# Second edge pass of a two-layer graph kernel: x2 of edges summed feature-major, one scan of 128 rows, edges by j first

## The chip, the cores and the metric

One core of one Trainium2 chip runs the kernel. The metric is the device time in microseconds. The kernel before took 2018.41 us at the median of 3 runs (2012.19 to 2025.36).

## The reference

Two graph layers run one after the other over 100,000 nodes of 64 features and 25,000 edges sorted by destination, all float32. Every layer normalises its input first and adds its result to it.

```python
h = maximum(layernorm(x), 0)                        # rows of 64
# layer 0
score = sum(h[src] * h[dst], -1)
a = softmax of score over the edges of one dst
agg = segment_sum((h @ W_conv + b_conv)[src] * a, dst)
out = agg + relu(h @ W_res + b_res)                 # r below is the relu
x2 = x + batchnorm(out)                             # mean and variance over all nodes
# layer 1
h2 = maximum(layernorm(x2), 0)
m = gelu(gelu([h2[src], h2[dst], edge_attr] @ W_m1 + b_m1) @ W_m2 + b_m2)
boxes = segment_sum(m, dst)
c = gelu([h2, boxes] @ W_c1 + b_c1)
return x2 + gelu(c @ W_c2 + b_c2)
```

Most nodes have no incoming edge, so for them `agg` and `boxes` are zero.

## The kernel before

The kernel has two dense passes over nodes and two passes over edges. A dense pass treats every node as if it had no edges, in 49 steps of 128 x 16 nodes. An edge pass handles 49 groups of 128 x 4 = 512 edges (the last group has 106 x 4) and puts the rows of nodes that do have edges right. A group has one partition per 4 neighbouring edges (EJ = 4 slots, j); the last edge of a run of equal destinations holds the run's result and scatters it over the dense row.

*First dense pass* (0 to about 340 us): layernorm, relu, the residual product r and the batch-norm sums. Meanwhile GpSimd gathers x of both ends of every edge, and SP (the queue of most transfers) stashes them in DRAM.

*First edge pass* (about 364 to 955 us), groups from the last to the first: centre, square, score, exp; the weighted rows are transposed to features by edges (L1334) with the edges of one j written in steps of 4, so that the 512 columns stand in edge order; VectorE scans them along the columns against a mask row "same destination as the next edge" (L802); the conv product (L1345) takes as its weights the scanned columns j, j + 4, j + 8 and so on, which brings the result back to rows. The product of r (L1362), its statistics, and `agg` follow. GpSimd scatters `agg` (put_agg, L600), then gathers it for the source ends (gather_agg, L596), and SP stashes that (stash_agg).

*Second dense pass* (about 963 to 1,483 us), written feature-major: the centring product against `less_mean`, a 128 x 128 matrix (L1416), transposes (L1429), the c and the out product, and the sum with x2 transposed back (L1463).

*Second edge pass* (about 1,484 to 1,983 us). The order of work is written out by hand: each engine has a loop over pairs of groups, a = 2i and b = 2i + 1, and waits on semaphores that count finished stages. Per group:

- SP loads x, r and `agg` of the edge rows (load_edges, L505 to L507), the attributes (load_attr), and one mask row "same destination as the previous edge" broadcast to 128 partitions (load_prev), one of 8 buffers.
- VectorE scales r and the source's `agg` by the batch-norm factor (scale_r, L973, L975). TensorE transposes `agg` of the destinations to 64 x 512 (fill_transpose, L1489), VectorE scans it, which fills the value forward along a run (fill_scan, L984).
- TensorE sums x, `agg`, r and the filled values as 128 edges by 512 in PSUM (sum_edges, L1500 to L1506): three products with the identity and four with `fill_b` (65 x 128; factor and offset of the batch norm). Its weights are the filled values with a step of 4.
- VectorE subtracts the row means (edge_x2, L727, L729), ScalarE squares and keeps x2 of the destination (copy_dst_x2, L1233), VectorE inverts the deviations (L661 and its neighbours) and applies relu and factor (edge_h2).
- TensorE transposes to features (transpose_pair, L1515), ScalarE copies (copy_edge, L1228), then message1 (L1525, L1527), gelu1, message2 (L1534), gelu2 (L1245), a second scan of 64 rows that sums messages (message_scan, L1010), edge_c (L1541), gelu_c, pair_out (L1552, two groups side by side), gelu_out, pair_back (L1563, back to rows), and the final add (edge_final, L1018).
- GpSimd scatters the result (put_final, L600): four scatters of 128 rows a group.

The body that sets TensorE's order in the second edge pass begins so (p and q are the groups of the pair before, u and v of the one before that):

```python
for i in range(PAIRS + 3):
    ...
    if is_group(p):
        transpose_pair(p)
    if is_group(u):
        edge_c(u)
    if is_group(p):
        message1(p)
    ...
    if is_group(a + 2):
        sum_edges(a + 2)
```

## Time and profile before

| | |
|---|---|
| median of 3 runs | 2018.41 us |
| the profiled execution | 2012.06 us, of which the span is 2010.3 |
| mean granted clock of TensorE | 0.839 of full speed |
| TensorE busy | 1445.0 us (72% of the span) |
| VectorE busy | 1382.3 us (69%) |
| ScalarE busy | 858.4 us (43%) |
| GpSimd busy | 1076.3 us (54%) |

These shares are averages over the four passes, whose limits differ. So the table says little about one pass; the stretches of the trace in the section of rows below do. A granted clock of 1.00 there is TensorE's full rate, and a busy count stands in brackets behind each busy time.

### The profile page before, as it was taken

The numbers are of one execution on the slowest core, as the hardware profiler recorded it, in microseconds if no ns is written. First come the engines' busy times: TensorE is split into PE (matmuls) and PEld (weight loads), VectorE is DVE, ScalarE is ACT, GpSimd is POOL, SyncE is SP. The second block draws the span as 40 slices with busy tenths as digits, with TensorE's granted clock in tenths as the row PEclk, the third lists the DMA queues.
The fourth block names the chain that finished last, engine by engine and source line by source line (L and its number), as shares of the span: only waits on it lengthen the run. The fifth ranks groups of instructions, "written<-read, shape, count | busy, mean of one in ns | idle before, by whom it ended". The sixth has DMA issues, their size and how long they took to land.

```text
span 2010.3 us, 21768 instructions
## 1 busy us (share of the span) xinstructions
PE 1445.0 (72%) x6129; PEld 882.2 (44%) x6129; DVE 1382.3 (69%) x2826; ACT 858.4 (43%) x1497; POOL 1076.3 (54%) x989
## 2 busy tenths in 40 slices
PE   4465555586668610388588887887858999999994
PEld 2232332476557510277344444444434555555551
DVE  8779997676668601286677776767637787877872
ACT  4467776222222100122467776766622433334342
POOL 7777877565556777455300016666670434444346
PEclk8678887666677655577799999999988999999996
DMA  7456665566553300134245455655354333343320
GB/s 218 158 182 217 219 207 173 196 218 213 193 173 112 102 28 23 40 94 165 96 147 178 154 182 160 210 181 182 114 152 127 94 127 114 109 129 100 121 72 16
DMA packets 140545, 286.37 MB, mean 142 GB/s; under 512 B 32192, under 2 KB 49417, under 8 KB 140428
## 3 DMA queue, kind: packets, MB, share of 16 engines
q1 hardware_dynamic: 108108, 254.36, 37.3%
q0 software_dynamic: 32320, 30.62, 6.4%
q8 instruction: 52, 0.85, 0.2%
q14 instruction: 65, 0.53, 0.1%
HBM read 164.51 MB, written 121.80 MB: 142 GB/s over the span
## 4 chain that ended last, share of the span: by engine, by line
PE 43%; DVE 20%; issue 17%; another core or an unknown queue 8%; ACT 6%; POOL 3%; DMA 2%; SPq 0%; POOLq 0%; DVEq 0%; ACTq 0%
PE banks L1506 4%; DVE stat L719 4%; PE banks L1362 3%; PE banks L1345 3%; PE banks L1527 3%; PE banks L1525 2%; PE banks L1416 2%; DVE stat L727 2%; PE banks L1534 2%; PE banks L1449 2%; PE banks L1439 2%; PE banks L1541 2%; PE banks L1500 2%; PE banks L1503 2%
## 5 line engine op out<-in xcount | busy, mean ns | idle before, releaser
L596 POOL DMA_INDIRECT agg_ring<-agg_rows,edge_idx x196 | 218.3, 1114 | 330.1 <-DMA edge_agg<-agg_ring 266.3
L600 POOL DMA_INDIRECT out<-agg,put_last x196 | 205.1, 1046 | 293.3 <-DVE agg L1018 229.0
L596 POOL DMA_INDIRECT gout<-in_x,edge_idx x192 | 217.8, 1135 | 127.0 <-DMA edge_x<-gout 67.3
L596 POOL DMA_INDIRECT x_ring<-in_x,edge_idx x200 | 230.6, 1153 | 67.8 <-issue 62.5
L600 POOL DMA_INDIRECT agg_rows<-agg,put_first x196 | 203.5, 1038 | 107.4 <-issue 58.5
L1315 PE MATMUL banks<-hT,packed 128*128 128x512 f32 (+1 forms) x196 | 133.9, 816 | 83.1 <-ACT hT L1073 63.1
L1345 PE MATMUL banks<-packed,sums 65*128 65x65 f32 (+1 forms) x392 | 98.3, 411 | 107.0 <-DVE sums L802 75.8
L719 DVE TENSOR_REDUCE stat<-esq_wide 128x8 f32<-128x512 f32 (+1 forms) x98 | 66.0, 675 | 137.8 <-issue 69.6
L1345 PEld LDWEIGHTS banks<-packed,sums 65*128 65x128 f32 (+1 forms) x392 | 96.7, 327 | 115.7 <-DVE sums L802 79.4
L1362 PE MATMUL banks<-packed,heT 128*128 128x128 f32 (+1 forms) x392 | 80.8, 371 | 77.4 <-issue 58.4
L719 DVE TENSOR_REDUCE stat<-sq 128x16 f32<-128x1024 f32 (+1 forms) x98 | 118.5, 1211 | 23.5 <-issue 11.7
L1439 PE MATMUL banks<-hT,packed 64*96 64x512 f32 (+1 forms) x392 | 113.7, 659 | 2.9 <-ACT hT L1175 2.9
L1506 PEld LDWEIGHTS banks<-fill_b,sums 65*128 65x128 f32 (+1 forms) x392 | 98.1, 324 | 36.1 <-DVE sums L984 25.9
L1182 ACT ACTIVATE cT<-banks,packed 96x512 f32<-96x512 f32 (+1 forms) x98 | 66.8, 682 | 106.4 <-PE banks L1439 87.9
L802 DVE TENSOR_TENSOR_SCAN sums<-same,sums,banks 65x512 f32<-65x512 f32 x48 | 61.0, 1271 | 74.0 <-remote 70.3
L1306 PE MATMUL banks<-ident,xc 128*128 128x128 f32 (+1 forms) x392 | 64.7, 319 | 64.9 <-DVE xc L733 36.2
L1134 ACT ACTIVATE rr<-banks 128x512 f32<-128x512 f32 (+1 forms) x49 | 29.3, 597 | 184.5 <-PE banks L1364 82.7
L1362 PEld LDWEIGHTS banks<-packed,heT 128*128 128x128 f32 (+1 forms) x392 | 69.6, 266 | 87.1 <-issue 62.2
L1449 PE MATMUL banks<-cT,packed 96*64 96x512 f32 (+1 forms) x392 | 106.7, 623 | 0.4 <-issue 0.4
L1506 PE MATMUL banks<-fill_b,sums 65*128 65x128 f32 (+1 forms) x392 | 93.4, 382 | 17.5 <-DVE sums L984 17.5
L1306 PEld LDWEIGHTS banks<-ident,xc 128*128 128x128 f32 (+1 forms) x392 | 55.2, 167 | 107.3 <-issue 76.4
L1315 PEld LDWEIGHTS banks<-hT,packed 128*128 128x128 f32 x196 | 43.7, 249 | 132.8 <-ACT hT L1073 83.0
(172 smaller groups left out, 3505.5 us busy)
## 6 DMA issues: line engine op xcount, KB each, us to landing
xt<-in_x SPq DMA_DIRECT2D x48, 512.0 KB
r_rows<-rT SPq DMA_DIRECT2D x48, 512.0 KB
xe<-edge_x SPq DMA_DIRECT2D x96, 256.0 KB
agg_rows<-rb SPq DMA_DIRECT2D x48, 512.0 KB
xt<-in_x_t SPq DMA_DIRECT2D x36, 512.0 KB, 4.8
out<-xc SPq DMA_DIRECT2D x36, 512.0 KB
edge_r<-rr SPq DMA_DIRECT2D x48, 256.0 KB
rT<-r_rows SPq DMA_DIRECT2D x24, 512.0 KB
```

The costliest lines, as they stand in the source:

```text
L596: A.indirect_dma_start(to, None, table[:, :], bass.IndirectOffsetOnAxis(ap=idx, axis=0), bounds_check=limit, oob_is_err=False).then_inc(si ...
L600: A.indirect_dma_start(table[:, :], bass.IndirectOffsetOnAxis(ap=idx, axis=0), rows_of, None, bounds_check=limit, oob_is_err=False).then_i ...
L719: V.tensor_reduce(total, rows(squares), AX, ALU.add).then_inc(st.sem, 1)
L802: V.tensor_tensor_scan(sums[n % 2][:, 0:c][:, ::-1], same[n % 2][0:D + 1, 0:c][:, ::-1], bank(4 + n % 2)[0:D + 1, 0:c][:, ::-1], carry, AL ...
L1182: A.activation(blocks(to[:, 0, :], p), blocks(bank(4)[0:H2, :], p), ACT.Gelu, bias=bc1[:, :])
L1306: ins = T.transpose(to[:, c:c + p], xc[s % CS][0:p, c:c + P], ident[0:p, 0:p])
L1315: T.matmul(blocks(W[1][:, c], p), wres2[:, :], blocks(hT[:, c], p), start=True, stop=True)\
L1345: ins = T.matmul(bank(n % 2)[0:p, j * (D + 1):(j + 1) * (D + 1)], sums[n % 2][:, j:p * EJ:EJ], wconv[:, :], start=(j == 0), stop=(j == EJ ...
L1362: T.matmul(bank(7)[0:p, j * P:(j + 1) * P], heT[n % 2][:, j * P:j * P + p], wres2[:, :], start=(j == 0), stop=False)
L1439: ins = T.matmul(blocks(bank(4 + i)[0:H2, :], p), wc1_node[i * D:i * D + D, :], blocks(hT[i * D:i * D + D, c], p), start=True, stop=True)
L1449: ins = T.matmul(blocks(bank(7)[i * D:i * D + D, :], p), wc2[:, :], blocks(cT[u % 2][:, i, :], p), start=True, stop=True)
L1506: ins = T.matmul(to[:, j * P:(j + 1) * P], fillT[g % 2][0:D + 1, j:p * EJ:EJ], fill_b[:, :], start=False, stop=(j == EJ - 1))
```

## The change

In the second edge pass x2 of the edges is built as features by edges. VectorE adds the source's `agg` to r (add_agg); TensorE transposes r and, later, x (transpose_r, transpose_x), ScalarE applies the batch norm's factor and offset to the transposed r (norm_edges), VectorE adds x and the filled `agg` (sum_x2). The centring product against `less_mean` (center_edges) brings rows back; squares and relu read PSUM. One scan of 128 rows does the fill of group n in rows 0 to 63 and the sum of messages of group n - 4 in rows 64 to 127; gelu2 writes into PSUM beside the transposed `agg`; the mask is two loads, one per half, in 4 buffers. ScalarE puts h2 of the destination beside the sums (place_dst) and keeps x2 of the destination (keep_dst); VectorE adds that to the pair's output before it is transposed back (pair_sum). The order of every engine's loop is new.

In both edge passes the edges of a group stand by j first (edge_layout): partition p and slot j hold edge j * 128 + p of the group, so columns of one j lie unbroken in the transposed tiles.

The diff, cut, with eight columns of indentation less:

```diff
-MS = 8
+MS = 4
+LAG = 4
...
-mask = [same[0], same[1]] + [t_[:, q * EG:(q + 1) * EG] for t_ in (rb[0], rb[1], xc[0]) for q in range(2)]
+mask = [same[0], same[1], rb[0][:, 0:EG], rb[0][:, EG:2 * EG]]
...
-m1T, m2T = heT, rr[4:6]
+carry = [sb(f"carry{q}", [P, 1]) for q in range(2)]
+m1T = heT
+x2e = [t_[:, :] for t_ in rr[4:6]] + [hT[:, q * EG:(q + 1) * EG] for q in range(2)]
+h2e = [t_[:, q * EG:(q + 1) * EG] for t_ in xt[1:4] for q in range(2)]
+dst_x2 = [t_[:, q * EG:(q + 1) * EG] for t_ in xt[4:6] for q in range(2)]
+scanned = [gout[1][:, q * EG:(q + 1) * EG] for q in range(2)]
...
     def load_edges(g):
-        C_as.done(sp, g - 4)
+        C_xt.done(sp, g - 4)
...
+    def load_prev(n):
+        C_sc.done(sp, n - MS)
+        if n < 2:
             sp.wait_ge(E_scan.sem, E_scan.after(G - 1))
-        elif g < 6:
-            sp.wait_ge(B_x2.sem, B_x2.after(S - 1))
-        elif g < MS:
-            B_st.all_done(sp, S)
-        load_same(mask[g % MS], prev_row, g, g, 0, P, C_sm)
+        elif n < MS:
+            sp.wait_ge(B_x2.sem, B_x2.after(S - 3))
+        load_same(mask[n % MS], prev_row, min(n, G - 1), n, 0, D, C_sm)
+        load_same(mask[n % MS], prev_row, max(n - LAG, 0), n, D, P, C_sm)
...
             if is_step(s):
                 load_r(s)
         if i == PAIRS - 1:
-            for g in range(2):
+            for g in range(4):
+                load_edges(g)
                 load_prev(g)
-            for g in range(4):
                 load_attr(g)
-                load_edges(g)
...
-    for i in range(PAIRS + 1):
-        a = 2 * i
+    for i in range(-1, PAIRS + 2):
+        a, b = 2 * i, 2 * i + 1
         due = min(G, stashed + 3)
         stash_agg(stashed, due)
         stashed = due
-        if i == 0:
-            for g in range(2, 4):
-                load_prev(g)
-        for g, do in ((a + 4, load_prev), (a + 5, load_prev), (a + 4, load_edges), (a + 5, load_edges),
-                      (a + 4, load_attr), (a + 5, load_attr)):
+        if LAG <= b + 2 < G:
+            load_attr(b + 2)
+        for n in (a + 4, b + 4):
+            if MS <= n < G + LAG:
+                load_prev(n)
+        for g in (a + 6, b + 6):
             if is_group(g):
-                do(g)
+                load_edges(g)
+        if LAG <= a + 4 < G:
+            load_attr(a + 4)
...
+    def add_agg(g):
+        p = edges_of(g)
+        here = side(rr[g % 4][0:p, :], 1)
         dve.wait_ge(C_ld.of(g), C_ld.after(g))
...
+        V.tensor_tensor(here, here, rows(ga[g % 4][0:p, :]), ALU.add).then_inc(C_ga.sem, 1)
+    def scan(n):
+        g = n - LAG
+        low, high = is_group(n), is_group(g)
+        r_ = slice(0 if low else D, P if high else D)
+        c_ = EG if low and high else edges_of(n if low else g) * EJ
+        if low:
+            dve.wait_ge(C_ft.sem, C_ft.after(n))
+            C_x.done(dve, n - 2)
+        if high:
+            dve.wait_ge(C_g2.sem, C_g2.after(g))
+            C_c.done(dve, g - 2)
+        dve.wait_ge(C_sm.of(n), C_sm.after(n))
+        C_sc.done(dve, n - 1)
+        V.tensor_tensor_scan(scanned[n % 2][r_, 0:c_], mask[n % MS][r_, 0:c_], bank(0)[r_, 0:c_],
+                             carry[1 - n % 2][r_, :], ALU.mult, ALU.add).then_inc(C_sc.sem, 1)
+        dve.wait_ge(C_sc.sem, C_sc.after(n, 1))
+        V.tensor_copy(carry[n % 2][r_, :], scanned[n % 2][r_, c_ - 1:c_]).then_inc(C_sc.sem, 1)
+    def sum_x2(g):
+        p = edges_of(g)
+        c_ = p * EJ
+        here = x2e[g % 4][:, 0:c_]
+        dve.wait_ge(C_r.sem, C_r.after(g))
+        dve.wait_ge(C_xt.sem, C_xt.after(g))
+        V.tensor_tensor(here, here, bank(1)[:, 0:c_], ALU.add).then_inc(C_x.sem, 1)
+        dve.wait_ge(C_x.sem, C_x.after(g, 1))
+        dve.wait_ge(C_sc.sem, C_sc.after(g, 1))
+        here = x2e[g % 4][0:D, 0:c_]
+        V.scalar_tensor_tensor(out=here, in0=scanned[g % 2][0:D, 0:c_], scalar=bn2[0:D, 0:1], in1=here,
+                               op0=ALU.mult, op1=ALU.add).then_inc(C_x.sem, 1)
...
+        C_fin.done(dve, g - 6)
+        relu_scale(rows(h2e[g % 6][0:p, :]), rows(bank(3 + g % 2)[0:p, :]), estat(3, g, p), C_h)
+    def pair_sum(k):
+        w, c_ = pair_shape(k)
+        here = outT[k % 2][0:w, 0:c_]
+        dve.wait_ge(C_og.sem, C_og.after(k))
+        V.tensor_tensor(here, here, dst_x2[k % 4][0:w, 0:c_], ALU.add).then_inc(C_g.sem, 1)
...
+        V.tensor_tensor(rows(agg_of(g, p)), side(bank(7)[0:p, :], g % 2), side(h2e[g % 6][0:p, :], 0), ALU.add)\
+         .then_inc(C_fin.sem, 1)
+    for q in range(2):
+        V.memset(carry[q][:, :], 0.0).then_inc(s_v, 1)
+    dve.wait_ge(s_v, 8)
+    for i in range(-3, PAIRS + 2):
...
             invert(i, P, 2 * R, 2 * R + ER * len(pair), C_inv, C_ss, pair[-1])
         for g in pair:
             edge_h2(g)
+        if 0 <= a + 2 < G + LAG:
+            scan(a + 2)
+        if is_group(a + 2):
+            sum_x2(a + 2)
+        if is_group(a - 4):
+            pair_sum(i - 2)
+        if 0 <= b + 2 < G + LAG:
+            scan(b + 2)
         if is_group(b + 2):
-            scale_r(b + 2)
-            fill_scan(b + 2)
+            sum_x2(b + 2)
+        if is_group(b + 4):
+            add_agg(b + 4)
+        for g in (a - 4, b - 4):
+            if is_group(g):
+                edge_final(g)
+        if is_group(a + 6):
+            add_agg(a + 6)
...
+    def norm_edges(g):
+        p = edges_of(g)
+        act.wait_ge(C_rt.sem, C_rt.after(g))
+        C_cen.done(act, g - 4)
+        if g == 0:
+            act.wait_ge(E_stat.sem, E_stat.after(G - 1))
+            act.wait_ge(B_c.sem, B_c.after(S - 1))
+        c = p * EJ
+        A.activation(x2e[g % 4][:, 0:c], bank(1)[:, 0:c], ACT.Identity, bias=bn2[:, 1:2],
+                     scale=bn2[:, 0:1]).then_inc(C_r.sem, 1)
+    def square_edges(g):
+        p = edges_of(g)
+        C_cen.done(act, g)
+        C_ss.done(act, g - 2)
+        if g == 0:
+            B_st.done(act, S - 4)
+        A.activation(esq[g % 2][0:p, :], bank(3 + g % 2)[0:p, :], ACT.Square).then_inc(C_sq.sem, 1)
+    def keep_dst(g):
+        p = edges_of(g)
+        h = (g % 2) * D
+        act.wait_ge(C_x.sem, C_x.after(g))
+        C_g.done(act, g // 2 - 4)
+        if g == 0:
+            act.wait_ge(B_bt.sem, B_bt.after(S - 1))
+        A.activation(dst_x2[(g // 2) % 4][h:h + D, 0:p * EJ], x2e[g % 4][0:D, 0:p * EJ], ACT.Copy)
...
+        here = bank(0)[D:P, 0:c]
+        A.activation(here, here, ACT.Gelu, bias=bm2[D:P, :]).then_inc(C_g2.sem, 1)
+    def place_dst(g):
+        c = edges_of(g) * EJ
+        act.wait_ge(C_sc.sem, C_sc.after(g + LAG))
+        if is_group(g + LAG):
+            act.wait_ge(C_x.sem, C_x.after(g + LAG))
+        A.activation(scanned[g % 2][0:D, 0:c], pairT[g % 4][0:D, 0:c], ACT.Copy).then_inc(C_z.sem, 1)
...
-        A.activation(outT[k % 2][0:w, 0:c], bank(6)[0:w, 0:c], ACT.Gelu, bias=bc2[0:w, :])\
+        A.activation(outT[k % 2][0:w, 0:c], bank(7)[0:w, 0:c], ACT.Gelu, bias=bc2[0:w, :])\
...
-    for i in range(PAIRS + 3):
+    for i in range(-2, PAIRS + 2):
...
+        p, q = a - 2, b - 2
+        for do, g in ((norm_edges, a + 4), (edge_gelu1, q), (edge_gelu2, p), (copy_edge, a)):
+            if is_group(g):
+                do(g)
+        if is_group(a - 4):
+            pair_gelu_out(i - 2)
+        for do, g in ((copy_edge, b), (edge_gelu2, q), (place_dst, p), (keep_dst, a + 2), (square_edges, a + 2),
+                      (edge_gelu_c, p), (norm_edges, b + 4), (place_dst, q), (square_edges, b + 2),
+                      (keep_dst, b + 2), (edge_gelu1, a), (edge_gelu_c, q)):
+            if is_group(g):
+                do(g)
...
-            ins = T.transpose(bank(4 + n % 2)[0:D + 1, j:p * EJ:EJ], weighted[n % 2][0:p, j, :],
+            ins = T.transpose(bank(4 + n % 2)[0:D + 1, j * p:(j + 1) * p], weighted[n % 2][0:p, j, :],
...
-            ins = T.matmul(bank(n % 2)[0:p, j * (D + 1):(j + 1) * (D + 1)], sums[n % 2][:, j:p * EJ:EJ],
+            ins = T.matmul(bank(n % 2)[0:p, j * (D + 1):(j + 1) * (D + 1)], sums[n % 2][:, j * p:(j + 1) * p],
...
+    def edge_blocks(to, source, p):
+        for j in range(EJ):
+            ins = T.transpose(to[:, j * p:(j + 1) * p], source[0:p, j * P:(j + 1) * P], ident[0:p, 0:p])
+        return ins
+    def transpose_r(g):
+        pe.wait_ge(C_ga.sem, C_ga.after(g))
+        C_x.part(pe, g - 2 if g % 2 else g - 3, 1)
+        C_r.done(pe, g - 1)
         if g == 0:
             pe.wait_ge(B_h.sem, B_h.after(S - 1))
+        edge_blocks(bank(1), rr[g % 4], edges_of(g)).then_inc(C_rt.sem, 1)
+    def transpose_x(g):
+        pe.wait_ge(C_ld.of(g), C_ld.after(g))
+        C_r.done(pe, min(g + 2 - g % 2, G - 1))
+        C_x.part(pe, g - 1, 1)
+        edge_blocks(bank(1), xe[g % 4], edges_of(g)).then_inc(C_xt.sem, 1)
+    def transpose_agg(n):
+        p = edges_of(n)
...
         for j in range(EJ):
-            ins = T.transpose(bank(0)[0:D, j:p * EJ:EJ], agg_of(g, p)[:, j * D:(j + 1) * D], ident[0:p, 0:p])
+            ins = T.transpose(bank(0)[0:D, j * p:(j + 1) * p], agg_of(n, p)[:, j * D:(j + 1) * D], ident[0:p, 0:p])
...
+    def center_edges(g):
+        p = edges_of(g)
+        to = bank(3 + g % 2)
+        pe.wait_ge(C_x.sem, C_x.after(g))
+        C_h.done(pe, g - 2)
+        if g == 1:
+            pe.wait_ge(B_cg.sem, B_cg.after(S - 1))
         for j in range(EJ):
-            ins = T.matmul(to[:, j * P:(j + 1) * P], fillT[g % 2][0:D + 1, j:p * EJ:EJ], fill_b[:, :],
-                           start=False, stop=(j == EJ - 1))
-        ins.then_inc(C_as.sem, 1)
+            ins = T.matmul(to[0:p, j * P:(j + 1) * P], x2e[g % 4][:, j * p:(j + 1) * p], less_mean[:, :],
+                           start=(j == 0), stop=(j == EJ - 1))
+        ins.then_inc(C_cen.sem, 1)
...
-        pe.wait_ge(C_h.sem, C_h.after(g, 1))
+        pe.wait_ge(C_h.sem, C_h.after(g))
         C_tc.done(pe, g - 1)
         for j in range(EJ):
-            ins = T.transpose(bank(3)[:, j:p * EJ:EJ], ec[g % 4][0:p, j * P:(j + 1) * P], ident[0:p, 0:p])
+            ins = T.transpose(bank(5)[:, j * p:(j + 1) * p], h2e[g % 6][0:p, j * P:(j + 1) * P], ident[0:p, 0:p])
...
     def message2(g):
         c = edges_of(g) * EJ
         pe.wait_ge(C_g1.sem, C_g1.after(g))
-        C_g2.done(pe, g - 1)
+        C_sc.part(pe, g - 1 + LAG if g else -1, 1)
...
-        pe.wait_ge(C_ms.sem, C_ms.after(g))
+        pe.wait_ge(C_z.sem, C_z.after(g))
...
+        T.matmul(bank(6)[0:H2, 0:c], wc1[:, :], scanned[g % 2][:, 0:c], start=True, stop=True)\
          .then_inc(C_c.sem, 1)
...
     def pair_out(k):
-        C_og.done(pe, k - 1)
+        C_fin.done(pe, 2 * k - 1)
...
+        pe.wait_ge(C_g.sem, C_g.after(k))
         for j in range(EJ):
-            ins = T.transpose(bank(7)[0:p, j * P:j * P + w], outT[k % 2][0:w, j:c:EJ], ident[0:w, 0:w])
+            ins = T.transpose(bank(7)[0:p, j * P:j * P + w], outT[k % 2][0:w, j * p:(j + 1) * p], ident[0:w, 0:w])
...
+    for i in range(-2, PAIRS + 2):
         a, b = 2 * i, 2 * i + 1
...
+        p, q = a - 2, b - 2
+        for do, g in ((transpose_r, a + 4), (message1, q), (message2, p), (transpose_agg, a + 2),
+                      (transpose_x, a + 2), (transpose_pair, a)):
+            if is_group(g):
+                do(g)
+        if is_group(a - 4):
+            pair_out(i - 2)
+        for do, g in ((transpose_pair, b), (message2, q), (transpose_agg, b + 2), (transpose_x, b + 2),
+                      (center_edges, a + 2)):
+            if is_group(g):
+                do(g)
+        if is_group(a - 4):
+            pair_back(i - 2)
+        for do, g in ((edge_c, p), (transpose_r, b + 4), (center_edges, b + 2), (message1, a), (edge_c, q)):
+            if is_group(g):
+                do(g)
...
-    idx[:, :, :G - 1] = four[:, :main].reshape(4, G - 1, P, EJ).transpose(2, 0, 1, 3)
-    rest = four[:, main:E].reshape(4, -1, EJ)
-    idx[:rest.shape[1], :, G - 1] = rest.transpose(1, 0, 2)
+    idx[:, :, :G - 1] = four[:, :main].reshape(4, G - 1, EJ, P).transpose(3, 0, 1, 2)
+    rest = four[:, main:E].reshape(4, EJ, -1)
+    idx[:rest.shape[2], :, G - 1] = rest.transpose(2, 0, 1)
```

## Rows read from the trace of the kernel before

**Rows 1.** Busy us (count) by stretch: PE, PEld, DVE, ACT, POOL; PEclk, DMA share, GB/s.

```profile
600.00:700.00 100.00, 71.92 (x315) 62.81 (x315) 73.05 (x181) 23.53 (x52) 69.93 (x63) 0.70 0.38 114
700.00:800.00 100.00, 13.85 (x54) 11.21 (x54) 8.21 (x26) 3.01 (x6) 76.22 (x79) 0.55 0.08 25
...
1000.00:1100.00 100.00, 84.99 (x499) 45.90 (x497) 73.38 (x144) 71.15 (x103) 0.00 (x0) 1.00 0.45 156
...
1700.00:1800.00 100.00, 100.00 (x351) 51.99 (x350) 79.50 (x158) 39.07 (x72) 44.16 (x44) 1.00 0.36 112
```

**Rows 2.** Timeline, TensorE, second edge pass: start us, duration us, engine, line, operation, count.

```profile
1728.39 0.75 PE L1563 MATMUL banks<-ident,rT 128*128 128x128 f32 x4
...
1728.98 1.02 PE L1500 MATMUL banks<-xe,ident 128*128 128x512 f32 x2
...
1731.13 1.91 PE L1506 MATMUL banks<-fill_b,sums 65*128 65x128 f32 x8
...
1733.31 0.60 PE L1515 MATMUL banks<-ident,ec_wide 128*128 128x128 f32 x4
...
1733.74 1.02 PE L1541 MATMUL banks<-sq,packed 128*96 128x512 f32 x2
...
1734.69 1.08 PE L1525 MATMUL banks<-attr,packed 32*80 32x512 f32 x2
...
1741.05 1.08 PE L1552 MATMUL banks<-rT,packed 96*64 96x512 f32 x4
...
1747.58 0.75 PE L1563 MATMUL banks<-ident,rT 128*128 128x128 f32 x4
```

**Rows 3.** Instructions by line and shape, 1,600 to 1,900 us: busy us, mean ns, idle before.

```profile
L729 DVE SCALAR_TENSOR_TENSOR ec_wide<-stat,banks 128x512 f32<-128x512 f32 x31 | 21.3, 688 | 1.1
L1245 ACT ACTIVATE rr<-banks,packed 64x512 f32<-64x512 f32 x31 | 21.2, 683 | 67.9 <-PE banks L1534 67.5
...
L984 DVE TENSOR_TENSOR_SCAN sums<-rb,sums,banks 64x512 f32<-64x512 f32 x15 | 19.0, 1266 | 0.0
L1228 ACT ACTIVATE sq<-banks 128x512 f32<-128x512 f32 x32 | 18.9, 589 | 76.0 <-PE banks L1515 76.0
...
L1515 PE MATMUL banks<-ident,ec_wide 128*128 128x128 f32 x124 | 18.6, 273 | 0.0
...
L1018 DVE TENSOR_TENSOR agg<-banks,agg 128x256 f32<-128x256 f32 x31 | 12.9, 417 | 0.0
...
L661 DVE SCALAR_TENSOR_TENSOR stat<-stat 128x16 f32<-128x16 f32 x48 | 8.4, 175 | 1.6
```

**Rows 4.** Chain of work that ended last: start us, us, what (second dense pass).

```profile
1065.24 1.79 PE banks L1416 x16
```

**Rows 5.** Line 1429, transposes of the second dense pass: ns min/median/max, first and last start.

```profile
L1429 PE MATMUL banks<-ident,esq_wide x96: 272/273/328, 988.3 to 1445.6; 128*128 128x128 f32 x96
```

**Rows 6.** Timeline, start of the second edge pass.

```profile
1506.75 1.76 SPq L437 DMA_DIRECT2D rb<-prev_row  x4
...
1512.24 1.27 DVE L984 TENSOR_TENSOR_SCAN sums<-rb,sums,banks 64x512 f32<-64x512 f32 x1 [17.79 <-issue]
```

**Rows 7.** Timeline, loads and first use of the last group.

```profile
1934.64 3.84 SPq L507 DMA_DIRECT2D weighted<-edge_agg  x1
...
1949.11 0.69 DVE L973 TENSOR_TENSOR rr<-rr,bn 106x512 f32<-106x512 f32 x1 [1.27 <-DMA weighted<-edge_agg]
```

**Rows 8.** Timeline, GpSimd's last scatter.

```profile
2000.88 1.56 POOL L600 DMA_INDIRECT out<-agg,put_last  x1 [0.31 <-issue]
```

**Rows 9.** Timeline, one pair of the first edge pass.

```profile
614.88 2.08 PE L1345 MATMUL banks<-packed,sums 65*128 65x65 f32 x8 [1.67 <-DVE sums L802]
...
616.79 1.35 PE L1362 MATMUL banks<-packed,heT 128*128 128x128 f32 x8
...
623.79 0.69 DVE L719 TENSOR_REDUCE stat<-esq_wide 128x8 f32<-128x512 f32 x1 [1.91 <-ACT esq_wide L1114]
...
631.53 2.08 PE L1345 MATMUL banks<-packed,sums 65*128 65x65 f32 x8 [1.49 <-DVE sums L802]
```

204 lines of the change are left out of this document (22 added, 182 removed).

## The prediction

> **What bounds the kernel now.** I read the engines' busy time by stretch first [rows 1]. Between 1,700 and 1,800 us, in the second edge pass, TensorE is busy for 100.00 us of 100 at a granted clock of 1.00, while VectorE has 79.50, ScalarE 39.07 and GpSimd 44.16: there, and in the 400 us around it, TensorE alone sets the pace. Between 600 and 700 us, in the first edge pass, TensorE (71.92) and VectorE (73.05) alternate at a clock of 0.70. Between 700 and 800 nothing moves but GpSimd, which issues 79 scatters, one every 1.27 us, while it works off scatters that queued up behind its gathers. The change does not touch that stretch.
>
> Then I read one pair of groups on TensorE [rows 2]. The transposes back to rows (L1563) start at 1728.39 and again at 1747.58: a pair takes 19.19 us. From start to start, the three sums through the identity (L1500 up to L1506) take 2.15; the four fill products with the next group's aggregate transposes (L1506 up to L1515) 2.18; four transposes of 128 x 128 (L1515 up to L1541) 0.43; one float32 product over 512 columns (L1541 up to L1525) 0.95, and 1.0 with its neighbours; the pair's two out products side by side (L1552) about 1.0.
>
> **TensorE's work.** Per group the change takes out the three identity sums (2.15) and the four fill products (2.18 - 0.43 = 1.75): 3.90. It adds two sets of four transposes, of r and of x, at 0.43 [rows 2, 3]: 0.86. It adds the centring product, eight passes against less_mean. The fill products load their weights with a step of four elements; the centring product loads them unbroken, as the second dense pass does, where sixteen passes of the same shape take 1.79 [rows 4]; so eight take 0.90. Net 3.90 - 1.76 = 2.14 a group. The transposes back lose their step too: 0.59 (L1563 up to L1500) to 0.43 a pair. A pair's TensorE work falls from 19.19 to 19.19 - 4.28 - 0.16 = 14.75.
>
> Results on TensorE that were written with a step of four elements into PSUM are now written unbroken. I price that at nothing: the pair transposes (L1515, with the step) take 273 ns each [rows 3], those of the second dense pass without it 273 at the median [rows 5]. The Trainium skill ("SBUF — State Buffer", section "Door 1: The DMA port swizzle") says that any non-contiguous PSUM access slows matmuls significantly. By that rule two sets of transposes a group would shrink as well, at most by all of their 0.86 us; the equal 273 speak against it, and the sum leaves it out.
>
> **The chain inside a pair.** The new order has a loop through three engines. One TensorE iteration runs transpose_r(a+4), message1(q), message2(p), transpose_agg, transpose_x, transpose_pair(a), pair_out, transpose_pair(b), message2(q): five sets at 0.43 and five products at 1.0, 7.15 us. From there gelu2(q) takes 0.68, the joint scan(b+2) 1.27, the copy of its carry 0.18 (as the small L661), the two adds of sum_x2(b+2) 0.69 each, add_agg(b+4) 0.42 [rows 3]: 3.93, and four hand-overs between engines, which I put at 0.1 each. Only then may transpose_r(b+4) run, which stands in TensorE's queue ahead of center(b+2), message1(a) and edge_c(q): 0.43 + 0.90 + 2.0 + 1.0 = 4.33. The loop is 15.8; with products at 0.95 it is 15.4. I take 15.7. So TensorE waits about 0.9 us a pair at transpose_r(b+4), and 3.5 of the 4.4 us arrive. Ends: 14.75 if nothing waits; 17.5 if the gelu that now writes over PSUM takes twice the 0.68, and hand-overs 0.3. The scan on 128 rows stays at 1.27, since 64 rows [rows 3] go at one row per lane.
> The Trainium skill ("ScalarE: Activation LUTs", "Step-by-step: what each stage is for") holds PSUM to be ScalarE's faster destination; no run here shows a ScalarE write to PSUM, and by it the loop would be a little below 15.7.
>
> **The other engines.** VectorE loses scale_r (0.69 + 0.42), one of two scans (1.27), the mean's reduction and subtraction (0.69 + 0.69) and an add of 256 (0.42), and gains add_agg (0.42), the carry copy (0.18), two adds (1.38) and half a pair_sum (0.34): -1.9 a group [rows 3], from 79.50% of 19.19 = 15.3 to 11.5 a pair. ScalarE gains norm_edges, place_dst and keep_dst (0.59 to 0.69 each) less copy_dst_x2 (0.4): 7.5 to about 10.4. GpSimd's eight scatters are 8 x 1.27 = 10.2. All stay under 15.7. DMA goes from a share of 0.36 to 0.44, as in the second dense pass (0.45) [rows 1]. On SP the masks are two loads instead of one and wait for scan(n-4) with four buffers instead of eight; the loads of edge rows and edge attributes stand behind them in the queue; a mask is used an iteration after its issue, so nothing late is expected.
>
> **Start, end, last group.** Before, the scan of group 2 waits 17.79 us [rows 6] for its mask, issued at 1506.75 behind the last stash of gathered aggregates. The new order loads masks 0 to 3 earlier, but load_edges(4) stands behind that same stash and add_agg(4) ends VectorE's iteration, so what becomes late next is the edge rows, at the same moment. The prelude behind it holds more work: +3 (0 to +6). The last group has 106 rows; its loads, issued at 1934.64, let VectorE go at 1949.11 [rows 7], 14.5 later. The new order asks about 7 us after the issue: +5 (0 to +8). The final adds come one iteration earlier, but GpSimd still has some 20 scatters of the last pairs to issue, and its last one, at 2000.88 and 1.87 long with its gap [rows 8], stands 8 us ahead of the span's end: -8 (0 to -15).
>
> **The first edge pass.** Here only two things change: the weighted transposes write unbroken (nothing, as above), and the conv product loads unbroken weights. Its eight passes hold TensorE from 614.88 to 616.79, 1.91; the eight of L1362, with twice the columns and unbroken weights, take 1.35 at most [rows 9]. So 0.6 to 1.0 less, 0.8 taken, on the way to the squares for which VectorE waits 1.91 of a period of 16.65. About 21 pairs run at that pace: -17 (0 to -40, where the whole wait goes). The gathers read other rows per call, the same number: nothing.
>
> **Sum.** 22 full pairs x 3.5 = -77; +3 + 5 - 8; -17: -94 against the profiled 2012.06 (span 2010.3, 1.8 around it): 1918. The median of the runs, 2018.41, stands 0.3% above the profiled run, so 1924; I say 1925.
>
> **Rivals.**
> *Half the gain.* The loop takes 17.5, by the upper end above, and the first edge pass gives nothing: 22 x 1.7 = 37 saved: about 1980. For it: three engines pass the same group in one iteration, where before each had a step in hand. Against: VectorE and ScalarE are each busy less than three quarters of 15.7.
> *Slower: TensorE's clock.* TensorE no longer runs without a break in the second edge pass. In the first edge pass, where it stops for VectorE each pair [rows 9], the granted clock is 0.70 [rows 1], between its levels of 1.2 and 2.4 GHz. At 0.70 the 14.75 us are 21.1, with the wait 22: 22 x 2.8 = +62, less 17: about 2065. It decides below a clock of about 0.77, where a pair passes 20 us. Against: the second dense pass stops as often, is busy 84.99 of 100, and has 1.00 [rows 1].
> *No change.* The clock falls part of the way, to 0.85: 17.4 + 1 = 18.4 a pair, -17, and the first edge pass gives nothing: about 2005. The same would come from a longer crawl of the 700 to 800 us kind, if the first edge pass changes its place against GpSimd's queue.
>
> **How the numbers follow.** The forecast has 0.71, half the gain 0.15, no change 0.07, the clock 0.07. One per cent, 20 us, is what a measurement of this kernel can tell from none. Faster by more than that: 0.86; within: 0.07; slower: 0.07. The forecast's own range: 14.75 a pair (-21), the first pass at -40 (-23) and the end at -15 give 1875; 16.5 a pair and no gain in the first pass give 1960. With half the gain taken in, 8 in 10 lie between 1880 and 1985.
>
> **What would show it.** A pair at 15.4 to 16.5 us in the second edge pass, TensorE at 93 to 96% and 1.00, a wait of about 0.9 us ahead of transpose_r of the odd group with VectorE's add_agg as its releaser, center at 0.90 a group. In the first edge pass conv at 1.0 to 1.3 and a pair near 15.8. It is wrong if the clock there falls, if the wait sits at message2 (the scan late) or at transpose_x (loads late), or if the stretch where only GpSimd moves grows by more than 20 us.

## The result, and the profile after

The changed kernel takes 2046.83 us (median of 16 runs, 2031.20 to 2059.11); the kernel before takes 2027.53 beside it (16 runs). The ratio is 1.0107, with a 95% interval of 1.0074 to 1.0140: slower by one per cent, where 1925 and a gain of five per cent were forecast. The profiled execution, 2061.95 us, lies 0.7% above its median, and that of before, 2012.06, 0.8% below its own; so the two traces are 50 us apart and the medians 19, and the traces are compared stretch by stretch, not by their ends.

Busy time by stretch of the changed kernel, columns as in [rows 1]; the first stretch lies in the first edge pass, the second in the second:

```profile
700.00:800.00 100.00, 13.98 (x50) 11.28 (x50) 3.50 (x8) 3.64 (x8) 75.95 (x79) 0.52 0.08 25
1700.00:1800.00 100.00, 84.78 (x354) 45.73 (x354) 58.99 (x132) 51.53 (x83) 37.39 (x39) 0.86 0.36 110
```

Between 1,700 and 1,800 us TensorE has gone from 100.00 to 84.78 busy, as work was taken from it, but the granted clock has gone from 1.00 to 0.86, and the pair from 19.19 us [rows 2] to 20.6: line 1253, the copy of the even group's transposed pair, starts at 1725.6, 1746.5, 1767.3 and 1787.9, and from one pair's final add to the next (L1017) the median of the first 20 steps is 20.57. Between 700 and 800 the stretch in which GpSimd alone moves stands as it did.

What a pair waits for is in the waits of the second edge pass, 1,600 to 1,900 us (engine and line that waited, what released it: us in total, times, longest):

```profile
POOL out L608 <- DVE agg L1017: 151.9, 15, 11.2
DVE gout L985 <- PE banks L1516: 59.6, 23, 2.8
ACT sq L1253 <- remote: 51.4, 14, 4.0
...
PE banks L1536 <- ACT sq L1253: 37.5, 13, 3.0
```

ScalarE's copy of the even group's transposed pair (L1253) waits 51.4 us in 14 pairs, 3.7 each, for something the profile calls remote, a release that it can put down to no instruction of the core. TensorE's next transposes (L1536, of the odd group) then wait for that copy. One such place in the timeline of all engines (start, duration, engine, line, operation; in brackets the idle time ahead and its releaser):

```profile
1763.63 0.60 PE L1536 MATMUL banks<-ident,xt 128*128 128x128 f32 x4
1763.64 0.97 POOL L608 DMA_INDIRECT out<-agg,put_last  x1 [0.30 <-issue]
...
1764.16 1.08 PE L1573 MATMUL banks<-rT,packed 96*64 96x512 f32 x4
...
1764.91 0.97 POOL L608 DMA_INDIRECT out<-agg,put_last  x1 [0.30 <-issue]
...
1767.34 0.60 ACT L1253 ACTIVATE sq<-banks 128x512 f32<-128x512 f32 x1 [3.86 <-remote]
1767.97 0.69 ACT L1287 ACTIVATE rT<-banks,packed 128x512 f32<-128x512 f32 x1
...
1768.09 1.09 PE L1536 MATMUL banks<-ident,xt 128*128 128x128 f32 x4 [2.85 <-ACT sq L1253]
1768.69 0.69 DVE L1012 TENSOR_TENSOR rT<-rT,xt 128x512 f32<-128x512 f32 x1 [1.24 <-ACT rT L1287]
```

TensorE's four transposes are recorded as done at 1764.23, and ScalarE, which has nothing else to do, starts to read them at 1767.34, 3.1 us later. ScalarE is not slow to react: the trace also keeps when a semaphore is raised, and the one that these transposes raise goes up at 1767.32. The results of the other engines are not late: TensorE starts 0.15 us after ScalarE's copy has ended (1767.94 to 1768.09), VectorE 0.03 us after L1287 (1768.66 to 1768.69). Nor are they late while scatters are being issued: 13 times between 1,600 and 1,900 us VectorE waits for a result that ScalarE ended in such a time, and starts 0.03 us behind it. The transposes behind the wait then take 1.09 instead of 0.60: the clock has fallen. It is otherwise in the two pairs ahead of GpSimd's first scatter of this pass at 1594.46:

```profile
1585.93 0.60 PE L1536 MATMUL banks<-ident,xt 128*128 128x128 f32 x4
...
1586.57 0.60 ACT L1253 ACTIVATE sq<-banks 128x512 f32<-128x512 f32 x1 [0.78 <-PE banks L1536]
...
1587.47 0.66 PE L1536 MATMUL banks<-ident,xt 128*128 128x128 f32 x4
```

Here the copy starts 0.04 us after the transposes' recorded end (1586.53), and the pair takes 15.87 us (message2, L1553, at 1568.16 and 1584.03). That is the pair that was forecast, 15.7; it lasts until the scatters begin.

The scatters come in bursts of eight, 9.9 us long, and the lateness comes at the end of a burst. In the unbroken bursts between 1,600 and 1,900 us, ScalarE or VectorE waits 54 times for a result of TensorE that ends up to 7.2 us after the burst's first scatter, and starts 0.04 us behind it each time. In the 29 cases from 7.3 us on it starts 0.2 to 3.2 us behind it, in 24 of them by more than 1 us.

The Trainium skill ("Perfetto Trace Analysis", section "Tensor Engine Instruction (MATMUL, LD_WEIGHTS)") holds the profiler's end of a TensorE instruction to be an estimate, and says that its signal goes out only when PSUM has acknowledged the write. The trace agrees: the end recorded at 1764.23 and the release at 1767.34 are two things. So from here on "late" means the gap between TensorE's recorded end and its consumer's start; whether the product itself or its signal is late, the trace does not tell.

### The profile page after: what moved, and what is told of

It reads as the page before. It is cut to its first block, busy times and chain, and to the rows that moved or that the text cites. A ratio compares the mean times of both kernels' runs of the same rounds, so it can differ in the third digit from the quotient of the medians.

```text
span 2060.1 us, 22137 instructions
## 1 busy us (share of the span) xinstructions
PE 1369.4 (66%) x6227; PEld 829.6 (40%) x6227; DVE 1300.6 (63%) x2757; ACT 941.6 (46%) x1595; POOL 1067.5 (52%) x989
## 4 chain that ended last, share of the span: by engine, by line
PE 30%; DVE 25%; issue 20%; another core or an unknown queue 14%; ACT 8%; POOL 1%; DMA 1%; DVEq 0%; SPq 0%; POOLq 0%; ACTq 0%
DVE stat L727 4%; DVE stat L735 3%; PE banks L1372 3%; PE banks L1426 3%; PE banks L1459 2%; PE banks L1527 2%; PE banks L1449 2%; PE banks L1546 2%; PE banks L1553 2%; PE banks L1544 2%; DVE xc L741 2%; PE banks L1355 2%; PE banks L1562 2%; DVE xc L737 2%
## 5 line engine op out<-in xcount | busy, mean ns | idle before, releaser
L608 POOL DMA_INDIRECT out<-agg,put_last x196 | 193.6, 988 | 322.6 <-DVE agg L1017 265.6
L1372 PE MATMUL banks<-packed,heT 128*128 128x128 f32 (+1 forms) x392 | 86.8, 391 | 135.2 <-issue 112.5
L1325 PE MATMUL banks<-hT,packed 128*128 128x512 f32 (+1 forms) x196 | 127.2, 783 | 74.5 <-ACT hT L1071 68.5
L1372 PEld LDWEIGHTS banks<-packed,heT 128*128 128x128 f32 (+1 forms) x392 | 75.2, 285 | 145.4 <-issue 119.3
L1355 PE MATMUL banks<-packed,sums 65*128 65x65 f32 (+1 forms) x392 | 78.1, 365 | 81.8 <-DVE sums L810 54.4
L727 DVE TENSOR_REDUCE stat<-sq 128x16 f32<-128x1024 f32 (+1 forms) x98 | 118.4, 1211 | 18.5 <-issue 16.3
L1355 PEld LDWEIGHTS banks<-packed,sums 65*128 65x128 f32 (+1 forms) x392 | 76.6, 282 | 91.2 <-DVE sums L810 59.1
L1364 PE MATMUL banks<-ident,ec_wide 128*128 128x128 f32 (+1 forms) x196 | 40.5, 345 | 88.2 <-issue 62.1
L923 DVE TENSOR_TENSOR xt<-xt,gout 128x512 f32<-128x512 f32 (+1 forms) x74 | 50.8, 687 | 72.9 <-ACT gout L1189 65.6
L1125 ACT ACTIVATE heT<-banks 128x512 f32<-128x512 f32 (+1 forms) x49 | 29.1, 595 | 146.5 <-remote 77.8
```

Source lines behind the costliest of these rows:

```text
L608: A.indirect_dma_start(table[:, :], bass.IndirectOffsetOnAxis(ap=idx, axis=0), rows_of, None, bounds_check=limit, oob_is_err=False).then_i ...
L727: V.tensor_reduce(total, rows(squares), AX, ALU.add).then_inc(st.sem, 1)
L1325: T.matmul(blocks(W[1][:, c], p), wres2[:, :], blocks(hT[:, c], p), start=True, stop=True)\
L1355: ins = T.matmul(bank(n % 2)[0:p, j * (D + 1):(j + 1) * (D + 1)], sums[n % 2][:, j * p:(j + 1) * p], wconv[:, :], start=(j == 0), stop=(j ...
L1372: T.matmul(bank(7)[0:p, j * P:(j + 1) * P], heT[n % 2][:, j * P:j * P + p], wres2[:, :], start=(j == 0), stop=False)
```

## The experiments

**Theory.** GpSimd's indirect DMAs, issued back to back, make TensorE's results arrive late. The order before hides it behind long products; the new order, in which short sets of transposes are handed over between engines, does not. **Rivals.** The second edge pass waits for its masks or rows on SP; the clock alone is at fault, as in the prediction's slower rival; the scatters' traffic, not their issuing, delays the others.

**Without the final scatters, in both kernels.**

```diff
-            for g in range(G):
-                put_final(g)
...
-            C_put.all_done(sp, G)
```

> The changed kernel without the last 196 scatters (the rows of the destinations are not put into the output). Theory 1, scatters: in the second edge pass TensorE's transposes are seen late by ScalarE (copy_edge starts 3 us after the four transposes it waits for) while GpSimd issues scatters. Without them a pair takes 15.9 us, as the two pairs ahead of the first scatter do (message2 at 1568.16 and 1584.03), the granted clock is 1.00 in that pass, and the whole is 22 x 4.7 + 16 of scatter tail = 119 us shorter than the changed kernel's 2047: about 1928. Theory 2, masks: the lateness comes from the four mask loads a pair, which stay, so a pair stays at 20.6 and only the tail goes: about 2031. Theory 3, the clock alone: the pass loses to the half clock whatever GpSimd does: 20 to 20.6 a pair, about 2031.

> The kernel before without the last 196 scatters (the rows of the destinations are not put into the output). Theory 1, scatters: the old order has TensorE busy without a break, its late results fall behind long products, so a pair stays at 19.2 and only the tail of scatters after the last add goes (22 us): about 2005. Beside the changed kernel without scatters (1928) that would leave 77 us, which is what the prediction expected of the second edge pass. If the old order also waits for late results, a pair falls below 19 and the total below 1990. Theories 2 and 3 say 2005 as well.

The changed kernel without its scatters took 1978.67, 0.9545 of before (0.9451 to 0.9639), a pair of 16.1; the kernel before without them 2051.76, 0.9847 (0.9745 to 0.9948), with its pair unchanged at 19.2. Between the two lie 73 us by the medians and 62 by the two ratios, where the prediction's pair term is 77. Busy time of 1,700 to 1,800 us in the changed kernel without them:

```profile
1700.00:1800.00 100.00, 93.87 (x448) 48.18 (x449) 74.69 (x175) 66.42 (x107) 0.00 (x0) 1.00 0.40 121
```

TensorE is at 93.87 and 1.00, inside the 93 to 96% that the prediction named. Its only wait for another engine is the one forecast, 0.9 us a pair at transpose_r for add_agg (1,650 to 1,900 us):

```profile
PE banks L1492 <- DVE rr L966: 15.1, 16, 0.9
```

So the sum of TensorE's work and of the loop holds where nothing is late, and what spoils it comes from GpSimd's scatters. The two clean kernels also show where the order before stands: it runs at 19.2 with and without scatters, since it waits for no engine within that pair.

That the order before hides late results, as the theory has it, its trace does not show. Its bursts have eight scatters too, in 10.4 us. Of TensorE's semaphores that the trace records as raised from 7 us into a burst on (1,600 to 1,900 us), 40 of 44 go up within 0.15 us of the recorded end; in the changed kernel 1 of 59 does. So in the kernel before there is next to nothing to hide, and a burst of eight is not enough by itself. What it takes besides is seen in part with the layout, below.

**Masks on SP.** In one kernel the mask loads were put behind the loads of edge rows (`mask_after_rows`), in another they were left out of the loop (`mask_once`).

```diff
-                for n in (a + 4, b + 4):
-                    if MS <= n < G + LAG:
-                        load_prev(n)
...
+                for n in (a + 4, b + 4):
+                    if MS <= n < G + LAG:
+                        load_prev(n)
```

> The changed kernel with the mask loads of a pair put behind the loads of the edge rows in SP's queue, so that they land some 8 us later, between the scatters of one pair and those of the next. Theory 1, scatters alone: TensorE's lateness stays at 3 us a pair, 20.6, about 2047. Theory 2, masks: with another place the lateness falls on other waits, with a pair at 16 to 18 us, or stays. Theory 4, both: results are late only while scatters and the mask loads are under way together; now they are apart, a pair takes 15.9 to 16.5 and the whole about 2047 - 22 x 4.4 = 1950.

> The changed kernel with four masks loaded at the start and used again for every later group (the sums then run over wrong edges), scatters in place. Theory 1, scatters alone: copy_edge of the even group still starts 3 us after its transposes, a pair takes 20.6. Theories 2 and 4, masks or both: the lateness is gone, a pair takes 15.9 and the whole about 1945.

The first took 2083.07, 1.0081 of before (1.0040 to 1.0122), the second 2078.20 in one run, beside 2065.51 before; the pair stayed near 20.6 in both. The mask loads are not it, and that rival falls; the loads of the edge rows stay in the run without scatters, where nothing is late, and were not taken out beside scatters.

**The scatters in two fours, or moved as one eight.** In the first kernel the odd group's four scatters wait for a scan (here `spread`), in the second all eight wait for it (`shift`).

```diff
                 pool.wait_ge(C_fin.sem, C_fin.after(g))
...
+                if g % 2:
+                    pool.wait_ge(C_sc.sem, C_sc.after(min(g + 7, G + LAG - 1), 1))
```

```diff
                 pool.wait_ge(C_fin.sem, C_fin.after(g))
+                pool.wait_ge(C_sc.sem, C_sc.after(min(g - g % 2 + 8, G + LAG - 1), 1))
```

> The changed kernel, but the four scatters of every odd group wait for the next iteration's first scan, so that they come about 6 us after those of the even group and not in one burst of eight. Theory 1a, depth of the burst: TensorE's results are late only towards the end of a burst (the first late set, of agg's transposes, is seen at about the end of the seventh or eighth scatter); in bursts of four they are on time, a pair takes 15.9 to 16.5, clock 1.00, and the whole is about 22 x 4.4 = 97 us shorter than the changed kernel: 0.96 of the kernel before. Theory 1b, any scatter: sets of transposes come late beside each scatter, so a pair stays above 19 us and the ratio at 1.00 or over.

> The changed kernel, but both groups' scatters wait for the next iteration's first scan: one burst of eight, begun 9 us later in the iteration than now. Theory 1a: the end of the burst still brings late results, now where message1 and edge_c run; those hold 5 us of work each way, so part of the 3 us is hidden: a pair at 16 to 18.5, ratio 0.96 to 0.99. Theory 1b: the late results stay with whatever short sets of transposes stand beside a scatter, 17 to 20 us.

Two fours: 1977.11, 0.9757 (0.9675 to 0.9839), a pair of 16.08 at 1.00. One eight in another place: 2061.93 beside 2022.75 (four runs, 2029.23 to 2067.86), with pairs from 16 to 24 us; the copy at L1253 is no longer late, but other hand-overs from TensorE and behind them are, at clocks of 0.92 and 0.89. So moving the burst moves the lateness, and parting it into bursts of 4.9 us takes it away, as the expectation for a burst's depth had it. The same place as above in the kernel with two fours, 4.99 us after the first four were issued:

```profile
1724.85 0.60 PE L1538 MATMUL banks<-ident,xt 128*128 128x128 f32 x4
...
1725.49 0.60 ACT L1255 ACTIVATE sq<-banks 128x512 f32<-128x512 f32 x1 [0.78 <-PE banks L1538]
...
1727.06 0.97 POOL L608 DMA_INDIRECT out<-agg,put_last  x1 [4.99 <-DVE carry L990]
```

The copy starts 0.04 us after the transposes' recorded end.

**Issuing or traffic.** In one kernel every index lies beyond the table, so that GpSimd issues the same DMAs and no row is written; in the other each scatter is a memset of 960 columns on GpSimd, which signals the same semaphore.

```diff
-                                       op0=ALU.mult, op1=ALU.add).then_inc(s_put, 1)
+                                       op0=ALU.max, op1=ALU.add).then_inc(s_put, 1)
```

```diff
-                    scatter(out, idx_of(put_last, g, j, p), agg_of(g, p)[:, j * D:(j + 1) * D], C_put.of(g))
+                    C_put.done(pool, g - 1) if j == 0 else pool.wait_ge(C_put.of(g), (g // 4) * 64 + 16 * j)
+                    A.memset(xt[0][:, 0:960], 0.0).then_inc(C_put.of(g), 16)
```

> The changed kernel with all indices of the last scatters beyond the table, so that GpSimd issues each scatter as before but no row is written (the rows of the destinations are left out of the output). If it is GpSimd's issuing that makes TensorE's results late, copy_edge of the even group still starts 3 us after its transposes and a pair takes 20.6. If it is the rows that the DMA engines read out of SBUF and write, the lateness goes and a pair takes 15.9.

> The changed kernel with each of the last scatters replaced by a GpSimd memset of 128 x 960 that no DMA follows (the rows of the destinations are left out of the output). If any work of GpSimd makes TensorE's results late, a pair stays near 20; if it takes an indirect DMA, a pair takes 15.9 as without scatters.

With every index beyond the table 2050.51 (one run, beside 2022.75), a pair of 20.6; its waits, 1,600 to 1,900 us:

```profile
ACT sq L1253 <- remote: 53.6, 15, 4.4
...
PE banks L1536 <- ACT sq L1253: 38.7, 14, 3.4
```

53.6 us in 15 pairs, as in the changed kernel with its 51.4 in 14: rows that are written make no difference. With memsets 1960.72 (one run), a pair of 16.05 at 1.00, although GpSimd is busy 45.82 of 100 us there, against 37.39 in the changed kernel, with eight memsets in 8.04 us without a gap. So it is neither GpSimd being busy nor the bytes (0.07 MB in those 300 us with every index beyond the table, 3.42 MB in the changed kernel), but GpSimd's indirect DMAs. Their packets still go out when nothing is written (3,840 and 3,758), so issuing and packets are not parted by this.

**One part of the change alone, and a pause after each group.** In the kernel before, the edges of a group are laid out by j first, with every slice unbroken, and nothing else (`j_first_only`). In the changed kernel, GpSimd waits until a group's four final scatters have landed before it issues the next four (`land_last`); then the same for the scatters of the first edge pass too (`land_both`); and in the kernel before, for those of the first edge pass alone (`before_land_agg`).

```diff
-                    ins = T.matmul(to[:, j * P:(j + 1) * P], fillT[g % 2][0:D + 1, j:p * EJ:EJ], fill_b[:, :],
+                    ins = T.matmul(to[:, j * P:(j + 1) * P], fillT[g % 2][0:D + 1, j * p:(j + 1) * p], fill_b[:, :],
...
```

```diff
-                G_p.done(pool, n - 4)
+                G_p.done(pool, n - 1)
...
-                C_put.done(pool, g - 4)
+                C_put.done(pool, g - 1)
```

> The kernel before with one part of the change alone: edges by j first in both edge passes, so that conv (first edge pass), the four fill products and the transposes back (second) load unbroken weights; the order of work is the old one. The prediction's prices: conv 0.8 us less on the way of each of 21 pairs in the first edge pass, -17; fill products 1.75 to 0.9 a group and transposes back 0.59 to 0.43 a pair, so a pair of the second edge pass falls from 19.19 to 17.3, -41; together -58, ratio 0.971. Rival: the step of four costs nothing in the pace of the first edge pass (GpSimd's scatters set its end), ratio 0.98. Rival: late results appear in the old order too once TensorE has less to do, pair 18 to 19, ratio 0.99 to 1.0.

> The changed kernel, but GpSimd waits for the landing of the group before (not of the fourth before) ahead of a group's last scatters: never more than four scatters are under way, with a short gap and no set distance. If the number of scatters on their way is what makes TensorE's results late, a pair takes 16 us as with the scatters spread (1.00 clock, ratio 0.976). If it is the time that GpSimd issues nearly without a pause, the gap of about 1 us is too short, and a pair stays at 18 to 20.6 (ratio 0.99 to 1.01).

> As the run before it, and also ahead of the scatters of agg in the first edge pass GpSimd waits for the landing of the group before. If late results are also why TensorE, VectorE and ScalarE stand nearly still from 680 to 840 us, that stretch shortens: the first edge pass ends at 850 to 900 us instead of 960, and the whole is a further 0 to 80 us shorter, as far as the gathers that follow the scatters let it. If something else holds that stretch, the first edge pass ends no earlier and the scatters, slower by their gaps, cost 10 to 20 us.

> The kernel before, with the same wait ahead of the scatters of agg alone. By the same theory the stretch from 680 to 840 us shortens in the old order as well, and the first edge pass ends at 850 to 900 us: ratio 0.96 to 1.0. By the rival it ends no earlier, ratio 1.005 to 1.01.

Beside 2031.50 before: the layout alone 2005.99, 0.9867 (0.9799 to 0.9935), a pair of 18.3 at 1.00, with TensorE at 96.43. The prices gave 17.3; 18 to 19 was the rival's, late results in the old order too. They are there: of 65 semaphores that TensorE raises from 7 us into a burst on, 50 go up late, by up to 2.0 us in the unbroken bursts, and ScalarE's L1245 starts 0.4 us behind its product's recorded end in nearly every pair. So in the old order too, edges by j first bring late results in this pass. Whether that comes by what TensorE reads and writes unbroken, or by which rows stand together in one scatter, was not tried apart; the run with every index beyond the table, where no row is written, speaks against the rows. That the late results cost all of the 1.0 us is not shown. Its four fill products on TensorE, second edge pass:

```profile
1732.58 1.06 PE L1506 MATMUL banks<-fill_b,sums 65*128 65x128 f32 x8
1733.47 0.60 PE L1489 MATMUL banks<-ident,agg 128*64 128x128 f32 x4
```

0.89 us from start to start, where [rows 2] have 1.75 once the 0.43 are taken off: what TensorE reads with a step of four as weights costs it 1.75 us instead of 0.89. `land_last` took 1975.76, 0.9766 (0.9695 to 0.9838), a pair of 16.06; GpSimd's pause after four scatters, 2 to 3 us:

```profile
1724.44 0.97 POOL L608 DMA_INDIRECT out<-agg,put_last  x1 [0.30 <-issue]
1728.53 0.97 POOL L608 DMA_INDIRECT out<-agg,put_last  x1 [3.12 <-DMA out<-agg,put_last]
...
1732.36 0.97 POOL L608 DMA_INDIRECT out<-agg,put_last  x1 [0.30 <-issue]
1735.59 0.97 POOL L608 DMA_INDIRECT out<-agg,put_last  x1 [2.26 <-DMA out<-agg,put_last]
```

Each pause costs GpSimd 2 to 3 us and gives each pair 4.5. And the stretch in which GpSimd alone moves goes away by the same edit: `before_land_agg` took 1931.38, 0.9546 (0.9474 to 0.9618), and `land_both` 1874.46, 0.923 by the medians. Busy time of 700 to 800 us, in the kernel before with that pause:

```profile
700.00:800.00 100.00, 84.67 (x390) 74.41 (x388) 85.88 (x217) 27.87 (x61) 59.22 (x52) 0.75 0.28 88
```

against TensorE 13.85 and VectorE 8.21 [rows 1]: the pass runs on, with its 52 scatters where 79 were. What had stood there is seen in the changed kernel's lines of that stretch:

```profile
702.35 0.63 PE L1374 MATMUL banks<-bias,ones 65*128 65x512 bf16 x1
...
746.73 0.60 ACT L1132 ACTIVATE rr<-banks 128x512 f32<-128x512 f32 x1 [46.11 <-remote]
```

TensorE's product is recorded as done at 702.98, and ScalarE copies it at 746.73, 43.8 us later.

**Both pauses in the kernel before; how long a pause; the clock by itself; the gathers.** `before_land_both` has both edits in the kernel before. `land_two` lets two groups of first-pass scatters be under way (`n - 2`), `land_three` waits in `land_both` for the gathers of the group before too. `hold_clock` gives TensorE six passes of products on a bank's unused rows to do where it waits, in the changed kernel without pauses.

```diff
-                G_p.done(pool, n - 4)
+                G_p.done(pool, n - 2)
```

```diff
+                    if is_group(b):
+                        for _ in range(3):
+                            T.matmul(bank(6)[96:P, 0:EG], ident[:, 0:32], packed[:, 0:EG], start=True, stop=True)
```

```diff
+                G_a.done(pool, g - 1)
```

> The kernel before with the wait for the landing of the group before ahead of both kinds of scatters. The old order hides late results in the second edge pass, so this should equal the run with the wait ahead of agg's scatters alone (0.955); with the changed kernel at 0.923 by the same two waits, the change is then worth 0.03 of the time before, 60 to 70 us, near the 77 + 17 of the prediction less its losses at the start. If the old order gains as much from the second wait as the changed one did, the change is worth less than 20 us.

> As land_both, but ahead of agg's scatters in the first edge pass GpSimd waits for the landing of the group but one before. A scatter lands about 1 us after its issue ends, so this wait is always met and GpSimd issues without a pause, with no more than two or three scatters under way. If the pause decides, the first edge pass stands nearly still again from 680 to 840 us and ends near 950. If the number under way decides (eight instead of sixteen allowed), it ends near 800 as in land_both.

> The changed kernel with three products of 512 columns, whose output nobody reads, in TensorE's queue ahead of the odd group's transposes, where it waits 3 us a pair for late results. If the half clock comes from that idle stretch, the granted clock in the second edge pass rises from 0.86 to 0.97 or more and a pair falls from 20.6 to about 19 (15.9 + 3.1): the lateness costs 3.1 and the clock 1.6. If the clock stays at 0.86, it does not come from this idle stretch, and a pair stays at 20.6 or grows by up to 3 us.

> As land_both, and ahead of a group's gathers of agg too GpSimd waits for the landing of the group before. If gathers make results late in the second dense pass in the same way, that pass (807 to 1388 us in land_both, 517 us in the kernel before) shortens by 20 to 60 us, and the whole by as much as the gathers, slower by their pauses, allow: ratio 0.90 to 0.92. If not, the gathers end later and the ratio is 0.92 to 0.935.

Beside 2065.11: `before_land_both` 1959.40, 0.9433 (0.9368 to 0.9499), its pair 19.2 still. `land_two` 2011.62 (one run): the stretch without progress is back, with 7.24 us of TensorE's work between 700 and 800. So in the first edge pass a pause for the landing of each group takes it away and a wait that leaves a group under way does not. The pause is not always enough: in the second edge pass of `land_two`, which has the edit of `land_last`, eleven pairs take 17.0 to 17.7, as the scan starts some 1.4 us behind the recorded end of transpose_agg. `hold_clock` 2077.88 (one run) is the row that parts lateness from clock:

```profile
1724.62 2.76 PE L1595 MATMUL banks<-packed,ident 128*32 128x512 f32 x6
1727.74 0.63 PE L1536 MATMUL banks<-ident,xt 128*128 128x128 f32 x4 [0.36 <-ACT sq L1253]
```

The added products fill the wait to 0.36 us, the transposes behind it take 0.63 again, the clock is 1.00 in that stretch, and this pair still takes 19.15 (L1553 at 1709.15 and 1728.30), the median pair 19.37. So of the 4.5 us between 16.06 (`land_last`) and 20.57, 3.3 are the late result and 1.2 the clock that falls where TensorE waits for it. `land_three` 1952.42, 0.9448 (0.9380 to 0.9515), lost what a pause gives elsewhere: its gathers end at 1490 instead of some 1,410, and the second edge pass waits for them.

**The best version again, with its interval, and one that stashes faster.** The kernel of `land_both` once more, and one that moves four groups of gathered aggregates in each iteration of the second dense pass instead of three.

```diff
-                due = min(G, max(stashed, 3 * (i - STASH)))
+                due = min(G, max(stashed, 4 * (i - STASH)))
```

> The changed kernel with GpSimd waiting for the landing of the group before ahead of both kinds of scatters, timed in more rounds. If the change is worth what its shorter loop saves (22 pairs x 3.1 us = 68 us, 0.033 of the time before), the ratio is 0.943 - 0.033 = 0.910 or a little above for the longer start; if the rest of the kernel gives it back, 0.93 to 0.943.

> The same with four instead of three groups of gathered agg stashed per iteration of the second dense pass, so that the last is stashed some 70 us earlier, ahead of that pass's end. If the second edge pass waits for that stash (its first mask and rows are asked for behind it), it starts at the end of the dense pass, about 20 to 30 us earlier. If four groups a pass-iteration make GpSimd issue without a pause, late results lengthen the dense pass by as much or more, and nothing is won.

With both pauses the changed kernel takes 1882.06 beside 2038.22, 0.9280 (0.9236 to 0.9325): seven per cent faster than the kernel before, the best of all. Four groups an iteration took 1938.50 at the median of four runs that lie far apart, 1902.70 to 1948.78. In the traced one, 1940.96, the dense pass ended at 1,474 us instead of 1,397. Nothing was won; how much it costs, that spread leaves open. The pair's stretch in the best version, 1,650 to 1,750 us:

```profile
1650.00:1750.00 100.00, 93.71 (x443) 47.38 (x442) 74.44 (x175) 66.34 (x107) 49.31 (x48) 1.00 0.44 133
```

## Why the prediction was wrong, step by step

**TensorE's work: right.** Centring a group holds TensorE for 0.89 (0.90 forecast), the fill products without their step 0.89; transposes written unbroken stay at 273 to 280 ns in the kernel with two fours, as the equal rows [rows 3, 5] said and against the Trainium skill's rule ("SBUF — State Buffer", "Door 1: The DMA port swizzle"); and with TensorE's results on time a pair takes 15.87 to 16.1 against 15.7, with the one wait that was forecast, 0.9 at transpose_r.

**The chain inside a pair: the step that failed.** It reads "five sets at 0.43 and five products at 1.0, 7.15 us", which has TensorE run without a break from transpose_r(a+4) to message2(q). Between transpose_pair(a) and transpose_pair(b) lies a round to ScalarE and back, as both write the bank that copy_edge(a) reads, and the sum put the wait for it at nothing without naming it. On time it is nothing: the copy starts 0.04 us behind the transposes and is over before TensorE is through with pair_out. At the end of a burst the copy starts 3.1 us late, and TensorE waits 2.85; with the clock that falls in that wait the pair stands at 20.6, outside both ends of the term, 14.75 and 17.5. The "four hand-overs between engines, which I put at 0.1 each" are others, and those of them that start at ScalarE or VectorE cost about that (0.03 to 0.19 us). The prediction had no row for a hand-over of TensorE beside scatters in this pass, as in its own order next to no engine waits for TensorE at the end of a burst; the row that it did have was read for something else, see below. The gelu that writes over PSUM, for which 17.5 was meant in part, took 653 ns (L1265, mean over 1,600 to 1,900 us) against 683 into SBUF [rows 3]: the Trainium skill's step ("ScalarE: Activation LUTs", "Step-by-step: what each stage is for") agrees, by 30 ns.

**The other engines: the second miss.** "GpSimd's eight scatters are 8 x 1.27 = 10.2. All stay under 15.7" counts GpSimd's own time. That holds (the waits show it idle for 10 us a pair), but it is not what these instructions cost: the price is paid on the engines that wait for TensorE.

**"The change does not touch that stretch": the clue that was passed over.** Between 700 and 800 us [rows 1] nothing but GpSimd moves. The prediction explained it by scatters "that queued up behind its gathers", which says why GpSimd is busy, and not why TensorE, VectorE and ScalarE stand still. The chain of waits of the kernel before in that stretch (start us, us, what) has the answer:

```profile
699.85 29.32 issue
729.17 0.02 ACT rr L1134
729.20 10.46 another core or an unknown queue
```

29 us and 10 us in which nothing that the trace shows is waited for, while GpSimd issues DMAs: the same late results, in the largest size. `before_land_agg` shows it.

**The first edge pass: -17 forecast, nothing came.** The step reads "0.8 taken, on the way to the squares for which VectorE waits". Number of scans of sums (one for each group) in two stretches of the pass, and the mean of eight pairs, 654 to 784 us, where it goes on:

| kernel | 400 to 640 us | 655 to 790 us | us a pair |
|---|---|---|---|
| before | 24 | 4 | stands |
| after | 26 | 4 | stands |
| layout alone | 24 | 2 | stands |
| before, pause in the first pass | 26 | 18 | 15.94 |
| before, both pauses | 24 | 16 | 16.59 |
| after, both pauses (`land_both`) | 27 | 19 | 15.73 |
| the same again (`land_both_long`) | 24 | 18 | 15.82 |

Beside the gathers, 400 to 640, no layout stands out from the rest. Where the pauses let the pass run, the unbroken weights do shorten the conv product, as the rows of 655 to 790 us show, first of the kernel before with its pause and then of the changed one with both (busy us, mean ns of one, idle before):

```profile
L1345 PE MATMUL banks<-packed,sums 65*128 65x65 f32 x143 | 35.7, 407 | 12.9 <-DVE sums L802 10.5 <-issue 2.4
```

```profile
L1355 PE MATMUL banks<-packed,sums 65*128 65x65 f32 x144 | 25.7, 337 | 15.2 <-DVE sums L810 13.5 <-issue 1.7
```

Eight passes a group come to 2.00 and 1.43 us of TensorE's time, 0.57 less, or 1.1 a pair. But the pairs differ by 0.1 to 0.9, and the two measurements of the order before alone by 0.65. So the product became shorter as forecast, and what failed is "on the way": the pair did not become shorter by as much. Of the 10.0 us in those rows 2.3 are back as idle time ahead of the same product (12.9 and 15.2), where TensorE waits for VectorE's scan; where the rest went was not followed.

**Start and end.** From the last gather's landing (1506.4 and 1538.5) to the first final add lie 54.1 us before and 54.6 after: +0.5 instead of +3. From the last final add to the end 27.4 and 23.7: -4 instead of -8. Both inside their ends. The last group's +5 does not stand out among the late pairs; in the best version it does, as 8.6: one step between final adds takes 24.61 instead of 16.06, while VectorE waits 8.18 us for that group's rows (L969 at 1786.82).

**The sum as it is.** From the first to the last final add the two traces have 422.3 us (L1018 at 1560.5 and 1982.8) and 443.3 (L1017 at 1593.1 and 2036.4): +21. By steps from one pair's final add to the next: of the first 20, 14 take 20.5 to 20.8 and six 18.5 to 19.2, against about 19.2 before, +18.5 in all; the last four, with the shorter last group, add 2.4; together +21. With -4 at the end that is +17, against the 19 between the medians. The 32 us by which the second edge pass starts later in the trace of after lie in passes that the change hardly alters, and the two profiled executions stand 31 us further apart than their medians; they are not put down to the change.

**The rivals.** The slower one had the right mechanism in part: TensorE no longer runs without a break, the clock falls, and the time came out near its 2065 (0.07). That nearness is chance: it took a clock of 0.70 and nothing else, and a gain of 17 in the first edge pass that did not come; what was there is 0.86, with a late result as its cause. By itself, `hold_clock` says, the clock is 1.2 us a pair. "No change" had the clock right, 0.85, and its pair of 18.4 lacks the lateness.

**Left open.** By which path GpSimd's issuing holds up what TensorE hands over, and whether the product or only its signal is late. Why bursts of eight do it with edges by j first and hardly ever in the kernel before's second edge pass. How short a pause is enough: two to three us after four scatters mostly are, none after eight is not. And why the change is worth 0.9433 to 0.9280, some 31 us (the two intervals leave it about 16 either way), with both pauses, when the pass's scatters alone run 57 us shorter (450.0 us from the first to the last in `before_land_both`, 392.6 in `land_both_long`); what takes the rest was not followed.

## What to carry to other kernels

A burst of indirect DMAs on GpSimd can be free for the engine that issues them and dear for every consumer of TensorE; where one runs beside short TensorE steps, let GpSimd wait for the landing of one group before it issues the next, and measure that first. A stretch of a profile in which a single engine moves is to be explained from the side of those that stand still. And a wait that a full TensorE never had to make has no row in its trace: a change that takes TensorE's work away should list every round to another engine in the new order, also those that it takes to be covered, and price them as they may be beside everything that runs there.

## What the runs showed of the hardware that was not expected

- Beside indirect DMAs that GpSimd issued every 1.27 us without a pause, what TensorE had done by its record was released up to 3.2 us late in the second edge pass, from 7.3 us into a burst of eight on (0.04 before that), and 43.8 us late in the first; ScalarE's and VectorE's results were not late (0.15 and 0.03 us). In the kernel before, 40 of 44 of TensorE's semaphores went up on time at that place of a burst: what else it takes is open.
- DMAs that write nothing, all their indices being beyond the table, do the same (53.6 us in 15 pairs against 51.4 in 14). Memsets on GpSimd do not (16.05 us a pair).
- After a wait of 2.85 us TensorE's next four transposes took 1.09 instead of 0.60 us, the lower of its two levels, 1.2 GHz of 2.4; with the wait filled they took 0.63.
- Weights that TensorE loads with a step of four elements cost the fill products 1.75 us a group, unbroken ones 0.89; results written with such a step cost nothing that can be seen (273 ns with it and without).
